# Softplus's sums and dt * x of three of six units on GpSimd, and two projections one slot earlier

## The chip, the cores and the metric

The kernel runs on one Trainium2 chip, on all 8 of its cores, and each core computes two of the 16 images; the cores exchange nothing. The metric is the device time in microseconds of the slowest core. Each core has five engines with an instruction stream of their own: TensorE (PE in the profile: matrix products, results in PSUM), VectorE (DVE), ScalarE (ACT: functions of one tensor with scale and bias), GpSimd (POOL) and SyncE (SP, which here only issues DMAs). They wait for each other on semaphores. SBUF is the working memory, PSUM holds what TensorE writes.

## The reference

Two layers run one after the other, each on the input plus what it gives (a residual). The first is a state-space layer on three orderings of the pixels (as they are, mirrored left to right, mirrored top to bottom), the second a neighbourhood attention with three window sizes. The change touches the first. Cut to what matters, for each image and ordering:

```python
xn = _ln(conv(x))                        # 32 channels, L = 1024 positions
xm, z = split(xn @ in_proj_w.T)          # 64 channels each
xc = _silu(causal_conv4(xm))
dbl = xc @ x_proj_w.T
dt = softplus(dbl[..., :2] @ dt_proj_w.T + dt_proj_b)
Bm, Cm = ...                             # 16 states each
def step(h, inp):                        # a scan over the 1024 positions
    dA = exp(dt_t[..., None] * A)
    h = dA * h + (dt_t * x_t)[..., None] * B_t[:, None, :]
    return h, einsum('bds,bs->bd', h, C_t)
y = (ys + xc * D_param) * _silu(z)
```

So softplus(v) = log(1 + exp(v)) and the product dt * x are needed for every channel and position ahead of the scan.

## The kernel before, in words

**Units and tiles.** An image and an ordering is a unit: two images by three orderings are units 0 to 5 (U or n in the code). A unit has 64 channels by 16 states, which are 1024 rows, so 8 tiles of 128 rows by 1024 positions. The 48 tiles T = 0 to 47 run through all five engines in a software pipeline; unit U has the tiles 8U to 8U + 7.

**One tile.** TensorE spreads the unit's dt over the 128 rows of a tile (`decay`, L1076) and dt * x likewise (`input`, L1056); it reads both from `stack`, three bf16 parts of dt and of dt * x. ScalarE takes the exponential of the first in place (`tile`, L1214). VectorE multiplies the second with B (`tile`, L1579) and then runs the scan of the tile before (`scan`, L1586). GpSimd multiplies the state with C (`scan`, L1735), and TensorE sums over states for two tiles at a time (`sum`, L1093), some tiles later.

**What is prepared beside the tiles.** For unit n, base = 8(n - 1) is the first tile of the unit before. Beside those tiles run: the projections `in_z` and `in_x` (both L1022), each into the same PSUM bank, so that the second waits until ScalarE has copied the first out (`front_free`); silu of z and of x on ScalarE between two table loads (L1232, L1234); the matrix product `dt` (L1028); the softplus; the product with x; and the split of both results into three bf16 parts. The softplus is written for exactness as max(v, 0) + log(1 + e), e = exp(-|v|), with a correction for the rounding of 1 + e: ScalarE gives |v|, v, e, 1 + e and log(1 + e), and VectorE does two operations on three operands and a subtraction (`sp_max` L1543, `sp_fix` L1549 and L1552) in slot base + 1, and dt * x (`dtx`, L1557) in slot base + 2. The split is `hi` (a cast on ScalarE), `rest` (the remainder, L797), `mid` (a cast of it) and `lo` (L803): of dt the `rest` is on VectorE and the `lo` on GpSimd, of dt * x the other way round. When both `lo` are there SyncE loads `stack`, which tile 8n reads first.

**What sets the order.** `schedule()` writes one list of steps for all engines. `put` appends, `at(slot, ..., lag)` hangs steps behind the tile of that number, on TensorE in that slot and on the others `lag` slots later. Each engine runs its steps strictly in this order, and in a slot T it has: TensorE decay T, the sum (odd T), input T + 1, then the hung steps; ScalarE the exponential T, then the hung steps; VectorE tile T, scan T - 1, then the hung steps; GpSimd the product of T - 1, then the hung steps. In slot 4 of a unit a gate product (L1597) is on VectorE too.

**A rule for GpSimd.** The table `AFTER_DVE` makes GpSimd's product of some tiles wait for a step of VectorE besides the scan: for unit n the product of tile base waits for the softplus, that of base + 1 for dt * x, of base + 2 for the remainder of dt, of base + 4 for both `lo`. So GpSimd stands still while VectorE runs these steps.

The buffers of the softplus are four quarters of `arena` (`sp_a`, `sp_e`, `sp_l`, `sp_u`), one set for the units 1 to 5.

Of the kernel before, what the change touches and what calls it, by code (L numbers as in the profile page):

```python
# [17 lines left out]
ALU = mybir.AluOpType  # L18
# [133 lines left out]
def schedule():  # L152
# [48 lines left out]
    for n in range(1, UNITS):  # L201
        first = TILES * (n - 2)
        base = max(first + TILES, 0)
        if n > 1:
            x_at = first + 5 - (n == 2)
# [5 lines left out]
            at(base - 1, ("dt", n), ("sp_exp", n), ("sp_log", n))  # L211
# [3 lines left out]
        at(base + 1, ("sp_max", n), ("sp_fix", n), lag=0)  # L215
        at(base + 2, ("dtx", n), lag=0)
# [143 lines left out]
PV_LAG = 8  # L360
WORK = schedule()


def after_dve():

    out = {}
    for n in range(1, UNITS):
        base = max(TILES * (n - 1), 0)
        for lag, name in enumerate(("dt", "dtx", "rest", None, "lo")):
            if name and base + lag >= 0:  # L370
                out[base + lag] = name, n
# [62 lines left out]
def program(nc, io, out_dram, planes, parts_dram, bc_dram):  # L434
    ctx = ExitStack()
    with ctx:
# [153 lines left out]
        one_e_done = sem("one_e_done")  # L590
        ln_done = sem("ln_done")
# [53 lines left out]
        at = [0]  # L645
# [131 lines left out]
        def part_of(eng, tt, item):  # L777
# [7 lines left out]
            else:  # L785
                eng.wait_ge(a_mid_done[f], I + 1)
                need(eng, qk_loaded, 16 * QK_LOADS * I)
                tt(parts[:, f, 2, :], rests[f], parts[:, f, 1, :], ALU.subtract).then_inc(a_lo_done[f], 1)

# [422 lines left out]
        def _(act):  # L1212
# [8 lines left out]
            for item in WORK["act"]:  # L1221
# [68 lines left out]
                elif name == "dt":  # L1290
# [6 lines left out]
                    A(sp_a, front, ACT.Identity, bias=w["dt_b"]).then_inc(act_read, 1)  # L1297
# [5 lines left out]
                elif name == "sp_log":  # L1303
# [4 lines left out]
                    A(sp_l, sp_e, ACT.Ln, bias=1.0).then_inc(ln_done, 1)  # L1308
                elif name == "hi":
# [103 lines left out]
        def _(dve):  # L1413
# [72 lines left out]
            for item in WORK["dve"]:  # L1486
# [50 lines left out]
                elif name == "sp_max":  # L1537

                    U = item[1]
                    dve.wait_ge(neg_done, U + 1)  # L1540
                    read_of(dve, ("dt", U))
                    sp_a, sp_e, sp_l, sp_u = sp_of[U > 0]
                    stt(sp_a, sp_a, 0.0, sp_e, ALU.max, ALU.add).then_inc(sp_w_done, 1)  # L1543
                elif name == "sp_fix":
                    U = item[1]
                    dve.wait_ge(sp_w_done, U + 1)
                    dve.wait_ge(one_e_done, U + 1)
                    sp_a, sp_e, sp_l, sp_u = sp_of[U > 0]
                    stt(sp_u, sp_u, -1.0, sp_a, ALU.add, ALU.subtract).then_inc(sp_v_done, 1)  # L1549
                    dve.wait_ge(ln_done, U + 1)  # L1550
                    dve.wait_ge(sp_v_done, U + 1)
                    tt(sp_l, sp_l, sp_u, ALU.subtract).then_inc(dt_done, 1)  # L1552
                elif name == "dtx":
                    U = item[1]
                    dve.wait_ge(dt_done, U + 1)
# [308 lines left out]
```

## Time and profile before

| | |
|---|---|
| device time, median of 3 runs | 374.31 us (374.0 to 376.11) |
| the profiled execution: its own time | 374.52 us |
| its span on the slowest core (core 6) | 372.7 us (all cores: 366.1 to 372.7) |
| PE busy | 294.8 us (79%) |
| DVE busy | 282.9 us (76%) |
| ACT busy | 212.5 us (57%) |
| POOL busy | 195.4 us (52%) |
| chain that ended last, by engine | PE 46%, DVE 27%, issue 17%, ACT 5% |

The span runs from the first to the last instruction of a core; the device time is some 2 us longer. The shares are means over stages with different limits: the first 58 us are the convolution and its normalisation, from there to 263 us run the 48 tiles, and the attention follows. Among the tiles the row of DVE in the 40 slices stands at 8 or 9 tenths from about 95 us to 230 us.

### The profile page before, as it was taken

To read this page: it belongs to the slowest core of one execution; us is meant where nothing else is said; L and a number is where in the kernel's file an instruction comes from. 1 tells how busy PE (TensorE), PEld (TensorE's weight loads), DVE (VectorE), ACT (ScalarE), POOL (GpSimd) and SP (SyncE) were. 2 spreads that over 40 slices of the span, in tenths; PEclk is the share of its full clock that TensorE was granted. 3 is DMA by queue.
4 is the path that set the end of the run, shared out by engine and by line. 5 is a ranking of instruction groups with operands and counts; after the bars stand their busy time and mean duration, and the time that the engine had idled before them with its cause. 6 is when DMAs were issued, how large, how long until landed. Compare 5 with 4: busy or idle time off the path is not lost.

```text
span 372.7 us, 4774 instructions; the slowest of 8 cores (366.1 to 372.7 us)
## 1 busy us (share of the span) xinstructions
PE 294.8 (79%) x1494; PEld 122.6 (33%) x1494; DVE 282.9 (76%) x525; ACT 212.5 (57%) x450; POOL 195.4 (52%) x182
## 2 busy tenths in 40 slices
PE   0799999967666776675877697498889989998884
PEld 0533223312110110110121131112257757965652
DVE  3423267885799989999999999998725576787883
ACT  1121486457666584675465474184442898986681
POOL 2200003575368866984865586696421755663560
PEclk9999999997885898988788879659965599996999
DMA  7759531653044704420340062002591029800001
GB/s 190 161 49 84 114 49 44 159 139 86 0 59 91 170 5 78 120 70 14 95 105 0 15 144 55 0 1 47 73 121 14 0 38 124 100 3 20 25 3 42
DMA packets 16251, 25.22 MB, mean 68 GB/s; under 512 B 3006, under 2 KB 10384, under 8 KB 16226
## 3 DMA queue, kind: packets, MB, share of 16 engines
q1 hardware_dynamic: 16082, 24.52, 35.6%
q10 hardware_dynamic: 144, 0.39, 0.4%
q8 instruction: 12, 0.20, 0.2%
q14 instruction: 13, 0.11, 0.1%
HBM read 11.92 MB, written 3.57 MB: 42 GB/s over the span
## 4 chain that ended last, share of the span: by engine, by line
PE 46%; DVE 27%; issue 17%; ACT 5%; POOL 2%; DMA 2%; ACTq 0%; DVEq 0%
DVE hs L1586 11%; PE psum L979 9%; DVE hs L1579 6%; PE psum L1144 4%; PE psum L1178 3%; PE psum L1135 3%; PE psum L1201 3%; PE psum L1093 2%; PE psum L1076 2%; PE psum L1002 2%; DMA xin<-in_x 2%; PE psum L1160 2%; DVE stack L1630 2%; PE psum L1056 2%; PE psum L924 2%
## 5 line engine op out<-in xcount | busy, mean ns | idle before, releaser
L1735 POOL TENSOR_TENSOR hs<-hs,arena 128x1024 f32<-128x1024 f32 x47 | 111.3, 2369 | 60.4 <-DVE hs L1586 21.5
L1586 DVE TENSOR_TENSOR_SCAN hs<-psum,hs 128x1024 f32<-128x1024 f32 x48 | 109.3, 2277 | 1.9 <-ACT psum L1214 1.9
L1214 ACT ACTIVATE psum<-psum,a_col 128x1024 f32<-128x1024 f32 x48 | 51.9, 1083 | 62.6 <-PE psum L1076 58.6
L1579 DVE TENSOR_TENSOR hs<-psum,arena 128x1024 f32<-128x1024 f32 x48 | 58.1, 1211 | 13.0 <-PE psum L1056 8.8
L1762 POOL TENSOR_TENSOR stack<-stack,rden 128x384 f32<-128x384 f32 (+4 forms) x50 | 34.8, 698 | 36.9 <-DVE rden L1637 36.8
L1076 PE MATMUL psum<-stack,pick_dt 96*128 96x512 bf16 x90 | 33.3, 458 | 22.6 <-DVE hs L1586 22.6
L1214 ACT ACTIVATE stack<-stack,mx 128x192 f32<-128x192 f32 (+4 forms) x100 | 41.2, 414 | 9.2 <-DVE mx L1630 9.1
L1056 PE MATMUL psum<-stack,pick_dt 96*128 96x512 bf16 x90 | 32.9, 454 | 13.3 <-DVE hs L1579 13.2
L979 PE MATMUL psum<-early 96*96 96x512 f32 x72 | 36.2, 646 | 1.9 <-DVE early L1501 1.9
L1093 PE MATMUL psum<-hs,consts 128*32 128x512 f32 x192 | 32.4, 756 | 0.1
L1630 DVE CUSTOM_DVE_ANT_0 stack<-psum,bias 128x192 f32<-128x192 f32 (+4 forms) x100 | 27.2, 308 | 5.6 <-PE psum L1160 5.3
L1178 PE MATMUL psum<-consts,stack 128*96 128x128 f32 (+4 forms) x164 | 27.9, 287 | 1.7 <-POOL stack L1762 0.7
L742 DVE COPY xz<-psum 96x512 f32<-96x512 f32 (+1 forms) x32 | 21.7, 680 | 6.8 <-PE psum L1178 6.6
L1076 PEld LDWEIGHTS psum<-stack,pick_dt 96*128 96x128 bf16 x90 | 7.3, 108 | 56.9 <-DVE hs L1586 37.7
L797 POOL TENSOR_TENSOR hs<-hs,part 128x512 f32<-128x512 f32 x1 | 1.2, 1156 | 44.3 <-ACT part L1214 44.3
L1056 PEld LDWEIGHTS psum<-stack,pick_dt 96*128 96x128 bf16 x90 | 6.6, 103 | 50.5 <-DVE hs L1579 29.4
L1144 PEld LDWEIGHTS psum<-wts,early 96*80 96x80 f32 (+4 forms) x164 | 20.0, 208 | 3.9 <-issue 3.2
L1144 PE MATMUL psum<-wts,early 96*80 96x32 f32 (+4 forms) x164 | 20.2, 283 | 0.1
L1178 PEld LDWEIGHTS psum<-consts,stack 128*96 128x96 f32 (+4 forms) x164 | 18.8, 138 | 3.9 <-issue 1.9
L979 PEld LDWEIGHTS psum<-early 96*96 96x96 f32 x72 | 11.8, 175 | 22.4 <-issue 20.4
L1214 ACT ACTIVATION_READ_ACCUMULATOR stack<-stack,mx 128x1 f32 (+3 forms) x100 | 18.9, 189 | 0.0
L1214 ACT ACTIVATE part<-arena 128x512 bf16<-128x512 f32 x20 | 12.1, 623 | 10.9 <-DVE arena L1557 8.4
(184 smaller groups left out, 487.7 us busy)
## 6 DMA issues: line engine op xcount, KB each, us to landing
arena<-bc_scratch SPq DMA_DIRECT2D x10, 512.0 KB
stack<-part SPq DMA_DIRECT2D x24, 192.0 KB, 3.0
qk_st<-parts SPq DMA_DIRECT2D x12, 192.0 KB, 6.2
hs<-parts SPq DMA_DIRECT2D x12, 192.0 KB, 6.6
xn<-xseq SPq DMA_DIRECT2D x4, 512.0 KB, 6.7
xin<-in_x SPq DMA_DIRECT2D x2, 384.0 KB, 7.2
out<-xin SPq DMA_DIRECT2D x4, 192.0 KB, 2.1
plane_scratch<-plane_scratch SPq DMA_DIRECT2D x2, 332.8 KB
```

What stands on the lines that cost most here:

```text
L979: i = nc.tensor.matmul(conv_ps[I][h][0:C, :], conv_w[:, tap, :], xpad[:, I, y0 + h * H // 2:y0 + (h + 1) * H // 2, x0:x0 + W], start=tap = ...
L1056: i = nc.tensor.matmul(dx_ps[:, columns(h)], pick_dt[:, t // 2, :], stack[:, v, 1, 2 * h + t % 2, :], start=True, stop=True)
L1076: i = nc.tensor.matmul(dt_ps[T % 2][:, columns(h)], pick_dt[:, t // 2, :], stack[:, U % 2, 0, 2 * h + t % 2, :], start=True, stop=True)
L1093: i = nc.tensor.matmul(y_ps[o:o + CB, :], sum_states[:, m, :], hs[:, (U * TILES + 2 * m + g) % RING, columns(h)], start=m == 0, stop=m == ...
L1144: m = nc.tensor.matmul(front[0:nk, index * CB:(index + 1) * CB], positions(xg[:, br, :], br, i, c), v_w[:, br, :], start=True, stop=True)
L1178: m = nc.tensor.transpose(pt_ps[0:nk, bank(I, p), o:o + nq], sc[0:nq, ring(I, p), h, at:at + nk], ident[0:nq, 0:nq])
L1214: return nc.scalar.activation(out, in_, func, **k)
L1579: tt(hs[:, T % RING, :], dx_ps, bc[:, v, 0, :], ALU.mult).then_inc(u_done, 1)
L1586: nc.vector.tensor_tensor_scan(state, dt_ps[T % 2], state, 0.0, ALU.mult, ALU.add).then_inc(scan_done, 1)
L1630: nc.vector.tensor_tensor_reduce(sc[0:nq, r, h, 0:nk], s_ps[0:nq, bank(I, p), h * SEG:h * SEG + nk], bias(br, i, h), -1.0, 3e38, ALU.add, ...
L1735: tt(state, state, bc[:, v, 1, :], ALU.mult).then_inc(hc_done, 1)
L1762: tt(e, e, rden[0:nq, r, :].rearrange("p (h o) -> p h o", o=1).to_broadcast([nq, HEADS, nk]), ALU.mult).then_inc(norm_done, 1)
```

## The change

A tuple `SP_POOL` names units 2, 4 and 5. For these units

- `sp_max`, `sp_fix` and `dtx` leave VectorE and go to GpSimd, one slot earlier in the lists. GpSimd has no operation on three operands here, so the arithmetic is cut otherwise: ScalarE takes Relu in place of a copy of v, and one more operation gives (1 + e) - 1; GpSimd then does an addition, two subtractions and the product.
- the product `dt` on TensorE, and with it the five, now six, operations of softplus on ScalarE, stand one slot earlier.
- `in_x` of units 4 and 5 stands one slot earlier, with the silus and the two table loads that hang with it (those of units 2 and 3 stay where they were).
- `AFTER_DVE` loses its entries for the softplus and dt * x of these units; those for the remainder and `lo` stay.

```diff
-            x_at = first + 5 - (n == 2)
+            x_at = first + 4 + (n == 3)
...
-            at(base - 1, ("dt", n), ("sp_exp", n), ("sp_log", n))
+            at(base - 1 - (n in SP_POOL), ("dt", n), ("sp_exp", n), ("sp_log", n))
...
-        at(base + 1, ("sp_max", n), ("sp_fix", n), lag=0)
-        at(base + 2, ("dtx", n), lag=0)
+        at(base + 1 - (n in SP_POOL), ("sp_max", n), ("sp_fix", n), lag=0)
+        at(base + 2 - (n in SP_POOL), ("dtx", n), lag=0)
...
+SP_POOL = (2, 4, 5)
...
-            if name and base + lag >= 0:
+            if name and base + lag >= 0 and not (n in SP_POOL and name in ("dt", "dtx")):
...
+        def softplus_by_pool(tt, name, U):
+            sp_a, sp_e, sp_l, sp_u = sp_of[1]
+            if name == "sp_max":
+                nc.gpsimd.wait_ge(ln_done, U + 1)
+                read_of(nc.gpsimd, ("dt", U))
+                tt(sp_a, sp_a, sp_l, ALU.add).then_inc(sp_w_done, 1)
+            elif name == "sp_fix":
+                nc.gpsimd.wait_ge(minus_done, SP_POOL.index(U) + 1)
+                tt(sp_u, sp_u, sp_e, ALU.subtract).then_inc(sp_v_done, 1)
+                nc.gpsimd.wait_ge(sp_w_done, U + 1)
+                nc.gpsimd.wait_ge(sp_v_done, U + 1)
+                tt(sp_l, sp_a, sp_u, ALU.subtract).then_inc(dt_done, 1)
+            else:
+                nc.gpsimd.wait_ge(dt_done, U + 1)
+                tt(sp_e, sp_l, xc[:, U % 3, :], ALU.mult).then_inc(dtx_done, 1)
...
-                    A(sp_a, front, ACT.Identity, bias=w["dt_b"]).then_inc(act_read, 1)
+                    A(sp_a, front, ACT.Relu if U in SP_POOL else ACT.Identity, bias=w["dt_b"]).then_inc(act_read, 1)
...
+                    if U in SP_POOL:
+                        act.wait_ge(one_e_done, U + 1)
+                        A(sp_u, sp_u, ACT.Identity, bias=-1.0).then_inc(minus_done, 1)
```

On GpSimd in the last tiles of unit 2 and the first of unit 3 (slots 23 to 28, where unit 4 is prepared) stood before: `hs<-hs,arena` the product with C (L1735), `bias` a piece of the attention's bias (L1709), L797 the remainder and L803 the `lo`:

```order
L1735 TENSOR_TENSOR hs<-hs,arena 128x1024
L1709 TENSOR_TENSOR bias<-qk_st,bias 100x100
L1735 TENSOR_TENSOR hs<-hs,arena 128x1024 x4
L797 TENSOR_TENSOR arena<-arena,part 128x512
L1735 TENSOR_TENSOR hs<-hs,arena 128x1024
L803 TENSOR_TENSOR part<-arena,part 128x512
L1735 TENSOR_TENSOR hs<-hs,arena 128x1024 x7
```

and in the changed kernel, where the product with C is L1760, the remainder L836 and the `lo` L842:

```order
L1734 TENSOR_TENSOR bias<-qk_st,bias 100x100
L1760 TENSOR_TENSOR hs<-hs,arena 128x1024
L800 TENSOR_TENSOR arena<-arena 128x512
L803 TENSOR_TENSOR arena<-arena 128x512
L806 TENSOR_TENSOR arena<-arena 128x512
L1760 TENSOR_TENSOR hs<-hs,arena 128x1024
L809 TENSOR_TENSOR arena<-arena,xz 128x512
L1760 TENSOR_TENSOR hs<-hs,arena 128x1024 x2
L836 TENSOR_TENSOR arena<-arena,part 128x512
L1760 TENSOR_TENSOR hs<-hs,arena 128x1024
L842 TENSOR_TENSOR part<-arena,part 128x512
```

Between the same products with C stand four more operations now: the softplus's three (L800 to L806) behind the product of tile 23, and dt * x (L809) behind that of tile 24.

On TensorE in slots 19 to 22 the rows before were, with L1022 for both projections (`xn,wts` is in_z of unit 4, `xn,in_xw` its in_x), L1076 the decays 20, 21 and 22, L1056 the inputs 20, 21 and 22, and L1093 the sums:

```order
L1093 MATMUL psum<-hs,consts 32x512 x4
L1056 MATMUL psum<-stack,pick_dt 128x512 x2
L1022 MATMUL psum<-xn,wts 64x512 x2
L1076 MATMUL psum<-stack,pick_dt 128x512 x2
L1056 MATMUL psum<-stack,pick_dt 128x512 x2
L1076 MATMUL psum<-stack,pick_dt 128x512 x2
L1093 MATMUL psum<-hs,consts 32x512 x4
L1056 MATMUL psum<-stack,pick_dt 128x512 x2
L1022 MATMUL psum<-xn,in_xw 64x512 x2
L1076 MATMUL psum<-stack,pick_dt 128x512 x2
```

and in the changed kernel, with L1061 for L1022, L1115 for L1076, L1095 for L1056 and L1132 for L1093:

```order
L1132 MATMUL psum<-hs,consts 32x512 x4
L1095 MATMUL psum<-stack,pick_dt 128x512 x2
L1061 MATMUL psum<-xn,wts 64x512 x2
L1115 MATMUL psum<-stack,pick_dt 128x512 x2
L1095 MATMUL psum<-stack,pick_dt 128x512 x2
L1061 MATMUL psum<-xn,in_xw 64x512 x2
L1115 MATMUL psum<-stack,pick_dt 128x512 x2
L1132 MATMUL psum<-hs,consts 32x512 x4
L1095 MATMUL psum<-stack,pick_dt 128x512 x2
L1115 MATMUL psum<-stack,pick_dt 128x512 x2
```

in_x moves ahead of decay 21, the sum and input 22, and stands one slot behind in_z; eight slots later unit 5's rows move in the same way.

## Rows read from the trace of the kernel before

**Rows 1.** Busy time by engine from tile 24 to tile 32: stretch, PE, PEld, DVE, ACT, POOL, granted clock, DMA

```profile
162.94:194.09 31.15, 22.28 (x81) 4.66 (x80) 30.96 (x24) 18.19 (x23) 21.39 (x11) 0.83 0.25 64
```

**Rows 2.** VectorE in order of time, units 4 and 5: start us, us, line

```profile
164.06 2.27 DVE L1586 TENSOR_TENSOR_SCAN hs<-psum,hs 128x1024 f32<-128x1024 f32 x1
...
169.56 0.66 DVE L1543 SCALAR_TENSOR_TENSOR arena<-arena 128x512 f32<-128x512 f32 x1
...
171.66 1.22 DVE L1579 TENSOR_TENSOR hs<-psum,arena 128x1024 f32<-128x1024 f32 x1
...
174.99 0.66 DVE L1557 TENSOR_TENSOR arena<-arena,xz 128x512 f32<-128x512 f32 x1
175.58 1.21 DVE L1579 TENSOR_TENSOR hs<-psum,arena 128x1024 f32<-128x1024 f32 x1
...
178.91 0.66 DVE L797 TENSOR_TENSOR arena<-arena,part 128x512 f32<-128x512 f32 x1
...
195.23 2.28 DVE L1586 TENSOR_TENSOR_SCAN hs<-psum,hs 128x1024 f32<-128x1024 f32 x1
...
211.33 0.74 DVE L1603 SCALAR_TENSOR_TENSOR ys<-xseq,wts,psum 96x512 f32<-96x512 f32 x1
```

**Rows 3.** GpSimd's operations by line and shape: count, busy us, mean ns, idle before

```profile
L1735 POOL TENSOR_TENSOR hs<-hs,arena 128x1024 f32<-128x1024 f32 x47 | 111.3, 2369 | 60.4 <-DVE hs L1586 21.5 <-DVE arena L1552 15.2 <-DVE arena L797 7.8
...
L797 POOL TENSOR_TENSOR arena<-arena,part 128x512 f32<-128x512 f32 x5 | 5.8, 1151 | 0.0
```

**Rows 4.** In order of time, VectorE beside a running operation of GpSimd

```profile
218.69 1.16 POOL L803 TENSOR_TENSOR part<-arena,part 128x512 bf16<-128x512 f32 x1
219.23 1.17 DVE L803 TENSOR_TENSOR part<-arena,part 128x512 bf16<-128x512 f32 x1
...
268.99 2.13 POOL L788 TENSOR_TENSOR parts<-rest,parts 96x1024 bf16<-96x1024 f32 x1 [1.17 <-ACT parts L1214]
269.20 3.00 DVE L788 TENSOR_TENSOR parts<-sq,parts 96x1024 bf16<-96x1024 f32 x1
```

**Rows 5.** In order of time, the projections that stand one slot apart, units 2 and 3

```profile
83.78 1.08 PE L1022 MATMUL psum<-xn,in_xw 128*64 128x512 f32 x4 [2.30 <-ACT xz L1214]
86.97 1.23 DVE L1579 TENSOR_TENSOR hs<-psum,arena 128x1024 f32<-128x1024 f32 x1 [1.44 <-PE psum L1093]
...
128.38 1.08 PE L1022 MATMUL psum<-xn,wts 128*64 128x512 f32 x4 [2.40 <-ACT xz L1214]
131.63 1.23 DVE L1579 TENSOR_TENSOR hs<-psum,arena 128x1024 f32<-128x1024 f32 x1 [1.37 <-PE psum L1056]
```

**Rows 6.** In order of time, slots 20 to 22 where unit 4's projections stand

```profile
149.49 0.60 PE L1056 MATMUL psum<-stack,pick_dt 96*128 96x512 bf16 x2 [0.40 <-DVE hs L1579]
151.93 0.63 ACT L1214 ACTIVATE part<-arena 128x512 bf16<-128x512 f32 x1 [1.17 <-POOL arena L797]
152.47 0.58 ACT L1214 ACTIVATE xz<-psum 128x512 f32<-128x512 f32 x1
156.30 1.21 DVE L1579 TENSOR_TENSOR hs<-psum,arena 128x1024 f32<-128x1024 f32 x1
```

**Rows 7.** TensorE in order of time, slot 27, at the lower clock

```profile
176.10 1.94 PE L1093 MATMUL psum<-hs,consts 128*32 128x512 f32 x8
177.97 1.03 PE L1056 MATMUL psum<-stack,pick_dt 96*128 96x512 bf16 x2
178.93 1.98 PE L1022 MATMUL psum<-xn,wts 128*64 128x512 f32 x4
```

**Rows 8.** In order of time, GpSimd, ScalarE and VectorE around unit 2's softplus

```profile
102.50 2.36 POOL L1735 TENSOR_TENSOR hs<-hs,arena 128x1024 f32<-128x1024 f32 x1 [0.66 <-DVE hs L1586]
...
111.78 0.63 ACT L1214 ACTIVATE part<-arena 128x512 bf16<-128x512 f32 x1 [1.85 <-DVE arena L1557]
113.70 1.09 ACT L1214 ACTIVATE psum<-psum,a_col 128x1024 f32<-128x1024 f32 x1
116.72 2.28 DVE L1586 TENSOR_TENSOR_SCAN hs<-psum,hs 128x1024 f32<-128x1024 f32 x1
```

## What the change does to the time: the prediction

> **What bounds the kernel now.** I read the busy times by stretch first. Between tile 24 and tile 32 VectorE is busy for 30.96 of 31.15 us and GpSimd for 21.39 [rows 1]: here VectorE is the bound, and GpSimd's rest is partly the waiting that the table for it asks for. Next I read VectorE in order of time. The three softplus operations of unit 4 begin at 169.56 and tile 26 follows at 171.66, 2.10 us later; dt * x begins at 174.99 and tile 27 follows at 175.58, 0.59 us later [rows 2]. So a unit's softplus takes 2.69 us out of the engine that bounds, and three units take 8.06. That is the most that can come back from the four operations. The rest of the reading asks who is late once they are gone.
>
> **What GpSimd pays, and when.** An operation of 512 columns takes it 1.15 us, the product with C 2.37 [rows 3]. For a unit it gets four of the first, 4.6 us. I count from the end of the scan of tile 23, at 164.06 + 2.27 = 166.33 [rows 2], where the product of tile 23 may start. In the new order come this product (to about 2.5), three sums (to 6.0 with the handovers), the product of tile 24 (8.4), dt * x (9.5) and the product of tile 25 (11.9), without a gap, since the scans of 24 and 25 are done by then.
>
> VectorE without softplus needs 3.33 us for a tile and a scan (171.66 to 174.99 [rows 2]), so it asks for the remainder of dt (L797) after three of them, at 10.0. dt * x is done at 9.5, so the remainder does find it done, with 0.5 us to spare. But GpSimd is then inside the product of tile 25, from which the table no longer keeps the two apart. What that means is seen in two rows: VectorE's `lo` began at 219.23 while GpSimd's had run since 218.69, and ended 0.55 after GpSimd's; in the attention VectorE's began at 269.20, GpSimd's ended at 271.12, and VectorE's only at 272.20 [rows 4]. In both VectorE did next to nothing until GpSimd was through. All four have two operands in SBUF; the tiles and scans, with one in PSUM, run beside GpSimd all the time. The remainder has two in SBUF, so I let it wait until 11.9 and end at 12.5. Before it began at 178.91, 12.6 after the same point, and ended at 13.2. Of unit 4's 2.69 us, 0.7 is left; the bounds are 0 and 2.69.
>
> **Unit 5** has the same list. From its scan's end at 195.23 + 2.28 = 197.51 VectorE has one operation more on its way (L1603, 0.74) and asks at 10.7, is held until 11.9 and is through at 12.5. Before, the operation behind the remainder began at 211.33, which is 13.8 [rows 2]. Gain 1.3, between 0.8 and 2.69.
>
> **Unit 2** has more on ScalarE and a piece of the attention's bias between GpSimd's operations (192 of 1024 columns, by the product's row some 0.45). From the product at 102.50 [rows 8]: 2.36, three sums, the piece, a product and dt * x give 112.4 with the handovers. ScalarE's cast of dt * x waits for that, and behind it stand a flip and the exponential of tile 11; from the start of this cast to the end of that exponential took 3.0 us before (111.78 to 114.79 [rows 8]). So the exponential is there at 115.4, and the scan of tile 11, which began at 116.72 and could now begin 2.1 earlier, begins at 115.4. Gain 1.3, between 0.5 and 2.69. Later `lo` may be held by GpSimd again; that lies in the 1.4 us that tile 16 waits for TensorE anyway [rows 5].
>
> The three gains are 0.7 + 1.3 + 1.3 = 3.3 of 8.06.
>
> **The projections.** in_x of units 4 and 5 now follows in_z by one slot, in the same PSUM bank. ScalarE's copy that frees the bank stands behind its second cast, and this waits for GpSimd's remainder: for unit 4 the cast begins at 151.93 after a wait for GpSimd, and the copy ends at 152.47 + 0.58 = 153.05, while TensorE is through with input 21 at 150.09 [rows 6]. It would stand still for 3.0 us, and decay 21, the sum and input 22 wait behind in_x. Units 2 and 3 have their projections one slot apart already, and there TensorE waits 2.30 and 2.40 us, and VectorE 1.44 and 1.37 us a slot later [rows 5]. The trace doesn't show the wait for the two places that change, so I bound it. At TensorE's upper clock (2.4 GHz) tile 16 began 3.25 after the held projection [rows 5]; the same 3.25 from 153.1 puts tile 22 at 156.35, against 156.30 [rows 6]: nothing lost, since `lo` fills VectorE's time there. At the lower (1.2 GHz) a projection takes 1.98, a sum to the end of the input behind it 2.9, a decay as an input 1.03 [rows 7], which puts tile 22 at 159.0: 2.7 lost. I take 1.4, from the two rows that show the thing itself. Unit 5's place repeats unit 4's: the remainder, product, remainder on GpSimd, cast and copy follow each other in the same way. Twice 1.4 is 2.8 lost.
>
> The moved group of ScalarE (two loads, silus) delays the exponential of tile 22 by some tenths, which lies inside these bounds. The sixth operation of ScalarE in each unit runs before GpSimd is through with its product, so it costs nothing. Unit 2's `dt` goes ahead of decay 7 on TensorE while VectorE has the normalisation's product to do; I cost it at nothing, at most a product of its size, 1.1 [rows 5]. The DMAs of `stack` are issued as `lo` ends, no later than before in units 4 and 5 and some tenths later in unit 2, and TensorE's own queue reaches tile 16 later than they land.
>
> **The sum.** 374.52 (the profiled execution) - 3.3 + 2.8 = 374.0; the median of the runs shown is 374.31, 0.2 below that execution, which gives 373.8.
>
> Two rules of the Trainium skill bear on this. GpSimd's row is 1.15 us where VectorE's has 0.66 [rows 2, 3], 1.7 times. "GPSIMD Engine Reference", section 4.1 (Engine selection), advises against elementwise work there, at about twice VectorE's time for two operands; by that an operation would be 1.32, the four of a unit 0.7 longer, units 4 and 5 later by as much, and the sum 375.2. The row decides, and the rule only adds to the upper end.
>
> **The rivals.**
> Slower: TensorE falls to the lower clock in both held places. For it: 3.0 us of standing still, longer than in rows 5, and slot 27 shows what the lower clock costs after a quiet stretch [rows 7]. Against it: after 2.30 and 2.40 us the projections ran 1.08, the upper level [rows 5]. It costs 2.7 twice, so 374.3 - 3.3 + 5.4 = 376.4, slower from the point where the two together exceed 5.2. "TensorE: Matmul & The Clock Gate", Part 1, says that "the default state is throttled, and activity releases the throttle"; by that rule this is the case that comes. No run here yet shows it at these two places.
> Faster: the clock holds in both places and `lo` hides the rest, so the waits cost 0.1 to 0.5 each: 374.3 - 3.3 + 0.6 = 371.6. For it the arithmetic for the upper clock above.
> All of it: VectorE isn't held beside GpSimd, and ScalarE isn't held in unit 2, so 8.06 comes back less 2.8: 369.0. Against it rows 4, and unit 2's chain.
> The change doesn't do what it says: GpSimd is 0.5 us slower than I counted and the remainder waits for dt * x too. Then VectorE waits for the same product of GpSimd in units 4 and 5 or slips in ahead of it; 374 to 375, inside the forecast.
>
> **How the numbers follow.** The forecast, most of the gain given back, has 0.48 with the last rival in it, and its own range is 372.4 to 376.1; slower 0.20; faster with the clock held 0.26; all of it 0.06. A measurement of this kernel tells 0.5%, 1.9 us, from no change. So faster 0.32, same 0.48, slower 0.20. The range of 370.4 to 376.8 leaves out most of the case in which all comes back, and the far end of the slow one.
>
> **What would show it.** In the changed profile: GpSimd without a gap from the product of tile 23 to that of tile 25; VectorE's remainder of units 4 and 5 taking 2 us and 1 us more than its 0.66, ending 0.55 after a product of GpSimd; the cast of dt * x on ScalarE in unit 2 waiting for GpSimd, and the scan of tile 11 for ScalarE; in_x of units 4 and 5 on TensorE waiting about 3 us for ScalarE, and tiles 22 and 30 on VectorE waiting for TensorE. Tile 24 would then begin later against tile 16 than before, tile 32 later by some 0.7 against tile 24, and tile 40 earlier. If the remainders take 0.66 beside GpSimd the first step is wrong; if tiles 22 and 30 wait for nothing, the second; a time under 372 or over 376 says the same.

## The result: 0.6% slower, and the profile after

Over 21 runs of each kernel, before and after in turn, the changed kernel takes 377.77 us in the median and the kernel before 375.65; the ratio is 1.0058 with a 95% interval of 1.0037 to 1.0079, which is 1.4 to 3.0 us slower. Medians are over all runs, ratios and intervals over those in which neither half of the chip ran clearly longer at a lower clock; the profiled executions of after and e5 are not among these, so what is read from them is told with its range over all 8 cores. The prediction said 373.8 (370.4 to 376.8), with no change as the likeliest case. The kernel before stood at 374.31 in the three runs that the prediction had, and stands at 375.65 here, so 1.3 of the 4.0 us between 373.8 and 377.77 are not the change's. The profiled execution of after took 378.44 us; its lines below are those of core 1, the slowest.

The page of the changed kernel: busy time by engine, the chain that ended last, and VectorE's tile (L1602) among the groups:

```profile
PE 295.6 (79%) x1494; PEld 122.0 (32%) x1494; DVE 279.3 (74%) x513; ACT 214.2 (57%) x453; POOL 210.3 (56%) x194
...
PE 52%; DVE 16%; issue 11%; POOL 10%; ACT 8%; DMA 2%; ACTq 0%; DVEq 0%; POOLq 0%
...
L1602 DVE TENSOR_TENSOR hs<-psum,arena 128x1024 f32<-128x1024 f32 x48 | 58.0, 1209 | 20.1 <-PE psum L1095 16.0
```

VectorE is busy 3.6 us less (its operations that left are 8.0; its five remainders take 6.9 where they took 3.3, as two of them are held, see below) and GpSimd 14.9 more, but TensorE rose from 46% of the chain to 52%, and the tiles now wait 16.0 us for TensorE's `input`, 8.8 before. The stretch of tiles 24 to 32, beside [rows 1]:

```profile
167.50:199.90 32.40, 21.20 (x80) 4.05 (x80) 30.35 (x20) 18.91 (x25) 26.21 (x15) 0.84 0.25 62
```

The stretch is 1.25 us longer than before, although VectorE has 0.6 us less to do in it: before it stood still for 0.2 us, now for 2.05. The granted clock of TensorE is nearly the same in both, 0.83 and 0.84: it is at its lower level for part of this stretch in either kernel, and what counts is who waits for TensorE at that time.

One core's stretch is one sample. The table gives the time from the start of one tile on VectorE to the start of another, from the trace of each core of the profiled execution; mean over the 8 cores, range in brackets for the whole.

| tiles | 8-16 | 20-24 | 24-28 | 28-32 | 32-36 | 36-40 | 8-40 |
|---|---|---|---|---|---|---|---|
| before | 33.2 | 14.9 | 16.6 | 14.6 | 18.5 | 15.7 | 130.0 (128.6-131.3) |
| after | 32.8 | 16.4 | 16.0 | 16.8 | 16.8 | 15.5 | 130.9 (129.3-134.0) |
| e1 in_x alone | 33.5 | 17.0 | 16.6 | 17.0 | 18.5 | 15.3 | 134.4 (133.1-135.3) |
| e2 in_z early | 32.6 | 14.7 | 16.0 | 14.6 | 16.7 | 15.8 | 127.0 (126.1-128.4) |
| e3 guard | 32.7 | 16.4 | 14.5 | 19.4 | 15.3 | 20.4 | 135.4 (133.5-136.9) |
| e4 both | 33.4 | 14.7 | 14.5 | 16.0 | 15.2 | 20.4 | 130.8 (129.6-132.3) |
| e5 busy | 33.2 | 16.1 | 16.0 | 17.9 | 16.8 | 15.8 | 132.3 (130.0-135.8) |
| e6 control | 33.5 | 14.9 | 16.6 | 14.7 | 18.7 | 15.6 | 130.5 (129.5-131.1) |
| e7 without unit 2 | 33.4 | 14.7 | 16.0 | 14.6 | 16.7 | 15.8 | 127.9 (127.3-128.8) |
| e8 in_z of unit 3 | 32.5 | 14.7 | 16.0 | 14.6 | 16.8 | 15.8 | 127.0 (124.9-129.4) |
| e9 load later | 30.9 | 14.7 | 16.0 | 15.0 | 16.7 | 15.7 | 125.6 (124.9-127.5) |
| e10 no shift | 35.7 | 14.7 | 17.3 | 14.5 | 18.0 | 16.5 | 133.3 (132.4-133.7) |

In tiles 16 to 20 every kernel takes 16.6. Read the first two lines: the change wins 0.4, 0.6 and 1.7 us where the softplus left VectorE (8-16, 24-28, 32-36) and loses 1.5 and 2.2 where in_x moved (20-24, 28-32).

The first of these places in the changed kernel, in order of time (start us, us, engine, line, what waited for what), with in_x L1061, decay L1115, sum L1132, input L1095:

```profile
153.89 0.63 ACT L1253 ACTIVATE part<-arena 128x512 bf16<-128x512 f32 x1 [0.26 <-POOL arena L836]
154.43 0.58 ACT L1253 ACTIVATE xz<-psum 128x512 f32<-128x512 f32 x1
155.06 1.97 PE L1061 MATMUL psum<-xn,in_xw 128*64 128x512 f32 x4 [2.67 <-ACT xz L1253]
156.97 1.03 PE L1115 MATMUL psum<-stack,pick_dt 96*128 96x512 bf16 x2
157.93 1.94 PE L1132 MATMUL psum<-hs,consts 128*32 128x512 f32 x8
159.80 1.03 PE L1095 MATMUL psum<-stack,pick_dt 96*128 96x512 bf16 x2
160.87 1.23 DVE L1602 TENSOR_TENSOR hs<-psum,arena 128x1024 f32<-128x1024 f32 x1 [2.56 <-PE psum L1095]
```

and the second, for unit 5:

```profile
184.80 0.62 PE L1095 MATMUL psum<-stack,pick_dt 96*128 96x512 bf16 x2 [3.00 <-DVE hs L1602]
...
187.25 0.63 ACT L1253 ACTIVATE part<-arena 128x512 bf16<-128x512 f32 x1 [2.97 <-POOL arena L836]
187.78 0.58 ACT L1253 ACTIVATE xz<-psum 128x512 f32<-128x512 f32 x1
188.41 1.97 PE L1061 MATMUL psum<-xn,in_xw 128*64 128x512 f32 x4 [3.00 <-ACT xz L1253]
...
193.30 1.22 DVE L1602 TENSOR_TENSOR hs<-psum,arena 128x1024 f32<-128x1024 f32 x1 [1.87 <-PE psum L1095]
```

The chain is as [rows 6] let expect: ScalarE's cast waits for GpSimd's remainder, behind it stands the copy that frees the bank, and in_x waits 2.67 and 3.00 us for it. What differs is what follows. From in_x on TensorE runs at 1.2 GHz in the first place: 1.97 for the projection that took 1.08 in [rows 5], 1.94 for the sum. So tile 22 begins 5.81 us after in_x and not 3.25. This is the dearest of the eight cores. In all 16 such places (two on each core) in_x or the sum behind it has at least part of its time at the lower level, and the tile begins 4.5 to 5.8 us after in_x; but on five cores in_x of unit 4 still takes 1.08 and the clock falls only behind it.

VectorE's remainder (L836) of unit 4 beside GpSimd's product (L1760) behind dt * x (L809):

```profile
179.49 1.27 POOL L809 TENSOR_TENSOR arena<-arena,xz 128x512 f32<-128x512 f32 x1
180.72 2.35 POOL L1760 TENSOR_TENSOR hs<-hs,arena 128x1024 f32<-128x1024 f32 x1
181.06 2.55 DVE L836 TENSOR_TENSOR arena<-arena,part 128x512 f32<-128x512 f32 x1
```

It takes 2.55 us instead of 0.66 and ends 0.54 after the product, as in [rows 4]. In unit 5 it takes 2.18. Over the cores it is 2.08 to 2.55 and 1.65 to 2.20.

In unit 2 ScalarE waits for GpSimd, and scan 11 (L1609) for ScalarE:

```profile
111.98 0.63 ACT L1253 ACTIVATE part<-arena 128x512 bf16<-128x512 f32 x1 [2.07 <-POOL arena L809]
...
113.89 2.09 ACT L1253 ACTIVATE psum<-psum,a_col 128x1024 f32<-128x1024 f32 x2
...
115.01 2.29 DVE L1609 TENSOR_TENSOR_SCAN hs<-psum,hs 128x1024 f32<-128x1024 f32 x1 [0.91 <-ACT psum L1253]
```

On this core there is a third such place. In both kernels in_z of unit 3 stands right behind its in_x and waits some 2.4 us for the same kind of copy ([rows 5]). In before it took 1.08 us on all 8 cores, and so it does here on seven, but not on core 1:

```profile
127.73 1.98 PE L1061 MATMUL psum<-xn,wts 128*64 128x512 f32 x4 [2.41 <-ACT xz L1253]
...
133.60 1.22 DVE L1602 TENSOR_TENSOR hs<-psum,arena 128x1024 f32<-128x1024 f32 x1 [4.62 <-PE psum L1095]
```

Tile 16 begins 5.87 us after it instead of the 3.25 of [rows 5], and tiles 8-16 take 35.5 us on this core against 31.9 to 33.2 on the other seven. In after and e2 to e5, which all have unit 2's softplus on GpSimd with the shifts, this in_z is at the lower level on 5 of 40 cores (35.4 or 35.5 us each time); in before, e1, e6 and e7 on none of 32. Whether unit 2's move brings it on is not shown by so few.

### The profile page after: what moved, and what is told of

Read it like the earlier page. It is cut to its first block, busy times and chain, and to the rows that moved or that the text cites. A ratio compares the mean times of both kernels' runs of the same rounds, so it can differ in the third digit from the quotient of the medians.

```text
span 376.6 us, 4771 instructions; the slowest of 8 cores (364.1 to 376.6 us)
## 1 busy us (share of the span) xinstructions
PE 295.6 (79%) x1494; PEld 122.0 (32%) x1494; DVE 279.3 (74%) x513; ACT 214.2 (57%) x453; POOL 210.3 (56%) x194
## 4 chain that ended last, share of the span: by engine, by line
PE 52%; DVE 16%; issue 11%; POOL 10%; ACT 8%; DMA 2%; ACTq 0%; DVEq 0%; POOLq 0%
PE psum L1018 9%; DVE hs L1609 6%; POOL hs L1760 5%; PE psum L1183 4%; PE psum L1132 4%; PE psum L1115 3%; PE psum L1217 3%; PE psum L1174 3%; PE psum L1240 3%; PE psum L1061 3%; PE psum L1095 2%; DVE hs L1602 2%; ACT psum L1253 2%; PE psum L1041 2%; PE psum L1199 2%
## 5 line engine op out<-in xcount | busy, mean ns | idle before, releaser
L1760 POOL TENSOR_TENSOR hs<-hs,arena 128x1024 f32<-128x1024 f32 x47 | 111.7, 2378 | 49.0 <-DVE hs L1609 26.5
L1609 DVE TENSOR_TENSOR_SCAN hs<-psum,hs 128x1024 f32<-128x1024 f32 x48 | 109.3, 2278 | 2.4 <-ACT psum L1253 2.4
L1602 DVE TENSOR_TENSOR hs<-psum,arena 128x1024 f32<-128x1024 f32 x48 | 58.0, 1209 | 20.1 <-PE psum L1095 16.0
L1115 PE MATMUL psum<-stack,pick_dt 96*128 96x512 bf16 x90 | 33.4, 460 | 20.5 <-DVE hs L1609 20.5
L1095 PE MATMUL psum<-stack,pick_dt 96*128 96x512 bf16 x90 | 31.6, 438 | 12.7 <-DVE hs L1602 12.7
L1132 PE MATMUL psum<-hs,consts 128*32 128x512 f32 x192 | 32.4, 759 | 0.1
L836 POOL TENSOR_TENSOR hs<-hs,part 128x512 f32<-128x512 f32 x1 | 1.2, 1153 | 43.5 <-ACT part L1253 43.5
L1115 PEld LDWEIGHTS psum<-stack,pick_dt 96*128 96x128 bf16 x90 | 7.0, 106 | 56.2 <-DVE hs L1609 35.4
L1095 PEld LDWEIGHTS psum<-stack,pick_dt 96*128 96x128 bf16 x90 | 6.5, 101 | 48.7 <-DVE hs L1602 26.1
L1253 ACT ACTIVATE part<-arena 128x512 bf16<-128x512 f32 x20 | 12.2, 624 | 15.8 <-POOL arena L809 6.6
L1018 PEld LDWEIGHTS psum<-early 96*96 96x96 f32 x72 | 11.8, 175 | 22.4 <-issue 20.4
```

The lines of the kernel that those rows point to most:

```text
L1018: i = nc.tensor.matmul(conv_ps[I][h][0:C, :], conv_w[:, tap, :], xpad[:, I, y0 + h * H // 2:y0 + (h + 1) * H // 2, x0:x0 + W], start=tap = ...
L1095: i = nc.tensor.matmul(dx_ps[:, columns(h)], pick_dt[:, t // 2, :], stack[:, v, 1, 2 * h + t % 2, :], start=True, stop=True)
L1115: i = nc.tensor.matmul(dt_ps[T % 2][:, columns(h)], pick_dt[:, t // 2, :], stack[:, U % 2, 0, 2 * h + t % 2, :], start=True, stop=True)
L1132: i = nc.tensor.matmul(y_ps[o:o + CB, :], sum_states[:, m, :], hs[:, (U * TILES + 2 * m + g) % RING, columns(h)], start=m == 0, stop=m == ...
L1253: return nc.scalar.activation(out, in_, func, **k)
L1602: tt(hs[:, T % RING, :], dx_ps, bc[:, v, 0, :], ALU.mult).then_inc(u_done, 1)
```

## The experiments

The theory: the change's gain is real, some 3 us, and the moved in_x costs more than it, because TensorE stands still there and then works at its lower clock. The rivals: the loss comes from GpSimd's longer list, or from VectorE's held remainder.

**e1: in_x alone,** the kernel before with one line of the change.

```diff
-            x_at = first + 5 - (n == 2)
+            x_at = first + 4 + (n == 3)
```

> The kernel before with one part of the change alone: in_x of units 4 and 5 (with its silus and table loads) one slot earlier; softplus and dt * x stay on VectorE and dt in its old slot. Theory (the move of in_x is what makes the change slow: TensorE held about 3 us behind ScalarE's copy, then at its lower clock): tiles 20 to 22 and 28 to 30 become 1.3 to 2.9 us longer, tiles 22 and 30 wait 1.2 to 2.8 us for TensorE, and the whole is 3 to 4 us slower than before, ratio 1.008 to 1.011. Rival (the move costs nothing by itself, the loss comes from GpSimd's longer list): ratio 0.998 to 1.002, tiles 22 and 30 wait under 0.3.

Measured 379.96 us, ratio 1.0118 (1.0080 to 1.0155), a little above the theory's range. Without any softplus on GpSimd tiles 20-24 and 28-32 become 2.1 and 2.4 us longer. The rival falls: the move costs by itself more than the whole change.

**e2: in_z one slot earlier as well,** on the changed kernel, so that two slots lie between the projections again.

```diff
-            at(first + 3 + 3 * (n == 3), ("in_z", n))
+            at(first + 3 + 3 * (n == 3) - (n > 3), ("in_z", n))
```

> The changed kernel with in_z of units 4 and 5 one slot earlier too, so that in_x again stands two slots behind it and ScalarE's copy that frees the bank stands ahead of the casts that wait for GpSimd. Theory (the held in_x is the loss): TensorE no longer waits 3 us ahead of in_x, the waits of tiles 22 and 30 on VectorE fall from 1.2 to 2.8 us to under 0.5, and 3 to 4 us come back: ratio to the kernel before 0.994 to 0.998. Rival (TensorE's clock falls in this stretch whether it is held or not, or GpSimd's longer list sets the end): the waits go but tiles 24 and 32 begin no earlier, ratio to before 1.003 to 1.008.

Measured 373.66 us, ratio 0.9881 (0.9839 to 0.9924), more than either expected. The same place in its trace (core 3, the slowest):

```profile
147.84 0.58 ACT L1253 ACTIVATE xz<-psum 128x512 f32<-128x512 f32 x1
...
151.31 1.98 PE L1061 MATMUL psum<-xn,in_xw 128*64 128x512 f32 x4
...
154.01 1.07 PE L1132 MATMUL psum<-hs,consts 128*32 128x512 f32 x8
...
157.13 1.21 DVE L1602 TENSOR_TENSOR hs<-psum,arena 128x1024 f32<-128x1024 f32 x1
```

The copy is through 2.89 us before in_x starts, in_x waits for nothing, and neither does tile 22; on all 8 cores tiles 22 and 30 wait for nothing. in_x runs at the lower clock on this core too, but it starts in time and the sum behind it is at the upper one. Where in_x is held (after, e1, e3), it or the sum has part of its time at the lower level at all 48 places, and the tile waits 1.2 to 4.2 us; where in_x stands as early but is not held (e2 and, below, e4, e6, e7), this is so at 38 of 64 places, and the tile waits at most 0.1. So the lower clock costs here only where TensorE is late with in_x. That standing still brings the clock down fits these counts, but they don't show it alone: the clock is often down in these slots without the hold. ScalarE's silus and table loads, which moved with in_x, stay moved in e2, so they are not the loss. Tiles 8-40 take 127.0, 3.9 less than after and 3.0 less than before: the gain of the softplus's move stands once the hold is gone.

**e6: the control,** the kernel before with in_x and in_z both one slot earlier and no softplus on GpSimd.

```diff
-            x_at = first + 5 - (n == 2)
-            at(first + 3 + 3 * (n == 3), ("in_z", n))
+            x_at = first + 4 + (n == 3)
+            at(first + 3 + 3 * (n == 3) - (n > 3), ("in_z", n))
```

> The kernel before with in_z and in_x of units 4 and 5 both one slot earlier; softplus and dt * x stay on VectorE and dt in its old slot. Theory (what the in_z edit gained is the softplus's move, no longer covered by the hold): as fast as before, ratio 0.997 to 1.003. Rival (the projections in these slots are better in themselves, whatever becomes of softplus): 0.988 to 0.994.

Measured 375.49 us, ratio 0.9942 (0.9899 to 0.9986), between the two expectations. Its tiles are those of before (130.5 against 130.0), so the moves of the projections give nothing there, and all of e2's 3.0 belongs to the softplus's move. But the ratio is clear of 1, about half of e2's gain in device time; what it shows must lie outside the tiles. Busy times from 250 to 360 us, in the attention, which no kernel here changes: first this run (core 0), then before (core 6):

```profile
250.00:360.00 110.00, 96.66 (x860) 64.17 (x852) 80.63 (x327) 79.04 (x272) 58.85 (x71) 0.94 0.36 48
```

```profile
250.00:360.00 110.00, 101.27 (x793) 65.82 (x788) 76.30 (x311) 75.05 (x257) 56.98 (x68) 0.85 0.36 48
```

The granted clock is 0.94 in the one and 0.85 in the other, and the cores of before alone go from 0.85 to 0.95 in this window. From the start of tile 47 to the end a core takes 107.9 to 117.0 us, in before (109.0 to 117.0) as in the others; in e6 seven cores take 110.5 to 110.8. Why the clock was higher there is open. A ratio of whole runs carries this; the table of tiles doesn't. So the steps below are read from the tiles.

**e5: TensorE kept at work while it is held.** The changed kernel, with the decay that comes next anyway done four times more (8 products) ahead of in_x of units 4 and 5.

```diff
+                    if name == "in_x" and item[1] in (4, 5):
+                        T = TILES * (item[1] - 2) + 5
+                        need(pe, scan_done, T - 1)
+                        for k in range(4):
+                            for h in range(2):
+                                nc.tensor.matmul(dt_ps[T % 2][:, columns(h)], pick_dt[:, T % TILES // 2, :], stack[:, T // TILES % 2, 0, 2 * h + T % 2, :], start=True, stop=True)
```

> The changed kernel in which TensorE runs the decay of the next tile four times more (its result is the same) ahead of the held in_x of units 4 and 5, so that it works for some 2.3 of the 3 us in which it stood still. Theory (the clock makes the held place dear: at the lower clock everything behind in_x takes twice as long): in_x takes 1.08 us and the sum behind it 1.07 instead of 1.98 and 1.94, the waits of tiles 22 and 30 fall from 1.2 to 2.8 us to under 0.5, and 2.5 to 4 us come back: ratio to before 0.990 to 0.997. Rival (the length of the hold itself makes it dear, not the clock): the waits stay at 1.2 or more, ratio 1.003 to 1.008.

Measured 377.02 us, ratio 0.9979 (0.9928 to 1.0030), between the two expectations. The two places part. Unit 4 on core 2 (the added products are L977, in_x is L1067, the sum L1138, the tile L1608):

```profile
153.25 1.90 PE L977 MATMUL psum<-stack,pick_dt 96*128 96x512 bf16 x8 [1.24 <-DVE hs L1615]
155.08 1.08 PE L1067 MATMUL psum<-xn,in_xw 128*64 128x512 f32 x4
...
156.62 1.07 PE L1138 MATMUL psum<-hs,consts 128*32 128x512 f32 x8
...
158.27 1.23 DVE L1608 TENSOR_TENSOR hs<-psum,arena 128x1024 f32<-128x1024 f32 x1 [0.34 <-PE psum L1101]
```

and unit 5 on the same core:

```profile
184.98 3.59 PE L977 MATMUL psum<-stack,pick_dt 96*128 96x512 bf16 x8 [1.59 <-DVE hs L1615]
188.50 1.98 PE L1067 MATMUL psum<-xn,in_xw 128*64 128x512 f32 x4
...
193.16 1.23 DVE L1608 TENSOR_TENSOR hs<-psum,arena 128x1024 f32<-128x1024 f32 x1 [3.75 <-PE psum L1101]
```

In unit 4 the clock stays up on seven of the eight cores, and tile 22 begins 3.19 us after in_x, waiting 0.34. There tiles 20-24 take 15.7 against 16.4 after and 14.7 in e2. The products themselves delayed in_x by some 0.5 (the copy was through at 154.61). So of the 1.7 us at this place the lower clock is at least 0.7, and about 1.2 if the delay is added back; the rest is the hold. On core 1 the same products ran at the lower clock (3.59 us, in_x 1.98), and tiles 20-24 took 18.7. In unit 5 this is so on all 8 cores: the products took 3.6 instead of 1.90, delayed in_x by some 2 us and made tiles 28-32 1.1 us longer than in after. On the core shown TensorE had stood for 2.5 us ahead of the last `input` as well, but that this made the difference is not shown. The expectation holds for unit 4 on seven cores and misses the rest. The ratio decides nothing here: it lies below that of after, while tiles 8-40 are 1.4 us longer, so it carries what lies outside the tiles, as in e6.

**e3 and e4: no product beside VectorE's remainder.** GpSimd's product of tile base + 1 waits for the remainder (not that of base + 2); e3 on the changed kernel, e4 on e2.

```diff
-                out[base + lag] = name, n
+                out[base + lag - (n in SP_POOL and name == "rest")] = name, n
```

> The changed kernel with GpSimd's product of tile base + 1 (9, 25, 33) waiting for VectorE's remainder of dt, in place of the product of base + 2, so that the remainder does not run beside a product. Theory (a remainder with two operands in SBUF stands still while GpSimd runs): the remainder of units 4 and 5 takes 0.66 us again instead of 2.55 and 2.18, tiles 24 to 28 and 32 to 36 become 1 to 2 us shorter; but GpSimd's own remainder comes some 1.1 us later, so in_x of unit 5 and tile 30 are held longer by as much, and the whole gains only 1 to 2 us against the changed kernel: ratio to before 1.000 to 1.003. Rival (the remainder was late for another reason, a wait for dt * x): it still takes over 1.5 us or waits as long, ratio 1.005 or more.

> The changed kernel with both edits: in_z of units 4 and 5 one slot earlier, and GpSimd's product of tile base + 1 waiting for VectorE's remainder. Theory: both losses go, and of the 8.06 us that leave VectorE 5 to 6 come back: ratio to before 0.984 to 0.990. Rival (VectorE isn't the bound in these stretches any more, TensorE's clock or GpSimd's chain to the next unit's stack is): no better than in_z alone, 0.994 to 1.000.

Measured: e3 380.05 us, ratio 1.0122 (1.0083 to 1.0162); e4 374.09 us, ratio 0.9961 (0.9933 to 0.9990). e3 misses its expectation, which let it gain 1 to 2 us against the changed kernel; it is slower than that by its ratio and by 4.5 us in tiles 8-40. The step itself does what it should; in e3 the remainder takes 0.67 on all cores, but in_x of unit 5 is held for 5.3 us on all cores (on core 1 5.31, after: 3.00), since GpSimd's own remainder comes later:

```profile
179.56 0.67 DVE L836 TENSOR_TENSOR arena<-arena,part 128x512 f32<-128x512 f32 x1
...
187.33 1.98 PE L1061 MATMUL psum<-xn,in_xw 128*64 128x512 f32 x4 [5.31 <-ACT xz L1253]
```

In e4, where nothing is held, the stall moves on to `lo`. First GpSimd, then VectorE on the same core (core 5), unit 5:

```profile
218.63 2.33 POOL L1760 TENSOR_TENSOR hs<-hs,arena 128x1024 f32<-128x1024 f32 x1
220.93 1.15 POOL L842 TENSOR_TENSOR part<-arena,part 128x512 bf16<-128x512 f32 x1
```

```profile
210.16 0.66 DVE L836 TENSOR_TENSOR arena<-arena,part 128x512 f32<-128x512 f32 x1
...
218.64 3.99 DVE L842 TENSOR_TENSOR part<-arena,part 128x512 bf16<-128x512 f32 x1
```

VectorE's `lo`, 0.66 when alone, stands through two operations of GpSimd and ends 0.55 after the second; on the eight cores of e4 it takes 3.45 to 4.01. Against e2 tiles 24-28 and 32-36 win 1.5 each, 28-32 and 36-40 lose 1.4 and 4.6. My theory of 5 to 6 us fell and the rival's range holds: in these kernels the remainder's stall is a debt that GpSimd's list collects later. So VectorE's held remainder is a real wait, but taking it away gains nothing here. "SBUF — State Buffer" of the Trainium skill, section "Who interferes with whom", says that a VectorE instruction with two SBUF inputs contends with a GpSimd instruction that reads SBUF, and that the port pair they share is an exclusive lock. The 0.66 against 2.55 agree; the 3.99 go further, as the waiting instruction didn't get in between two of GpSimd's.

**e7: without unit 2,** on e2.

```diff
-SP_POOL = (2, 4, 5)
+SP_POOL = (4, 5)
```

> The changed kernel with in_z of units 4 and 5 one slot earlier (as in the run with in_z alone, ratio 0.9881) and only units 4 and 5 in SP_POOL: unit 2's softplus and dt * x are on VectorE again. Theory (unit 2's move gains 0.5 to 1.3 us, since ScalarE waits for GpSimd there): tiles 8 to 16 become 0.5 to 1.3 us longer, ratio to before 0.989 to 0.993. Rival (unit 2's move costs, since its tile 16 was later on one core): 0.984 to 0.988.

Measured 373.00 us, ratio 0.9927 (0.9898 to 0.9957). Tiles 8-16 take 33.4 against 32.6 in e2, the others the same: unit 2 gains 0.8 in these two executions.

**e10: the move to GpSimd without the shifts:** the four operations on GpSimd, and in_x, dt and the steps of softplus in the slots of before; on the changed kernel.

```diff
-            x_at = first + 4 + (n == 3)
+            x_at = first + 5 - (n == 2)
...
-            at(base - 1 - (n in SP_POOL), ("dt", n), ("sp_exp", n), ("sp_log", n))
+            at(base - 1, ("dt", n), ("sp_exp", n), ("sp_log", n))
...
-        at(base + 1 - (n in SP_POOL), ("sp_max", n), ("sp_fix", n), lag=0)
+        at(base + 1, ("sp_max", n), ("sp_fix", n), lag=0)
-        at(base + 2 - (n in SP_POOL), ("dtx", n), lag=0)
+        at(base + 2, ("dtx", n), lag=0)
```

> The changed kernel without its shifts: units 2, 4 and 5 have the four operations on GpSimd, but in_x, dt and the GpSimd steps stand in the slots that the kernel before had. Theory (without the shift VectorE's remainder asks before dt * x is done): the remainder of units 4 and 5 waits 2 to 4 us for GpSimd, tiles 24 to 28 take 17 to 19 us instead of 16.0, tiles 20 to 22 take 8.1 as before, and what the hold cost is lost here instead: ratio to before 1.000 to 1.010. Rival (the shift buys nothing, GpSimd is in time anyway): tiles 24 to 28 stay at 16.0, ratio 0.988 to 0.994.

Measured 378.51 us, ratio 1.0059 (1.0038 to 1.0080). dt * x and the remainder of unit 4, on core 0:

```profile
179.85 1.26 POOL L809 TENSOR_TENSOR arena<-arena,xz 128x512 f32<-128x512 f32 x1
...
181.21 0.69 DVE L836 TENSOR_TENSOR arena<-arena,part 128x512 f32<-128x512 f32 x1 [3.36 <-POOL arena L809]
```

VectorE waits 3.36 us for GpSimd, tiles 24-28 take 17.3 and 8-16 35.7; tiles 20-24 and 28-32 lose nothing. So the shifts, taken together, are needed for the gain (no run takes them apart), and what was wrong was to move in_x without in_z. That this run costs as much as the change is a coincidence of two different losses.

**e8 and e9: the hold that was there before.** in_z of unit 3 stands right behind its in_x, and tile 16 waits for it ([rows 5], 1.37). e8 is e2 with this in_z in slot 10; e9 also issues the load of unit 4's xn two slots later.

```diff
-            at(first + 3 + 3 * (n == 3) - (n > 3), ("in_z", n))
+            at(first + 2 + (n == 2), ("in_z", n))
...
-            at((8, 12, 18)[n - 3], ("xn4", n), lag=0)
+            at((8, 14, 18)[n - 3], ("xn4", n), lag=0)
```

> The run with in_z alone (units 4 and 5, ratio 0.9881), and unit 3's in_z as well three slots ahead of its in_x (slot 10, before it stood in slot 14 right behind in_x). Theory (the same hold stands at tile 16, behind ScalarE's silu and table loads): the wait of tile 16 for TensorE, 1.37 to 4.6 us, goes, 1 to 2 us come back, ratio to before 0.983 to 0.986. Rival (VectorE's place is taken by the next wait, or in_z now waits for its own load in slot 10): 0.987 to 0.992.

> The run with in_z of unit 3 in slot 10 (ratio 0.9883; its tiles 8 to 16 took 30.7 to 31.5 us on three cores and 32.2 to 34.5 on five), and the load of unit 4's xn two slots later, behind the loads of stack of unit 2 instead of ahead of them. Theory (on the slower cores the loads of stack share the DMA engines with this 512 KB load and land late, and tile 16 waits for them): tiles 8 to 16 take 30.7 to 31.7 us on all cores, 1 us comes back on the slowest core, ratio to before 0.980 to 0.987. Rival (stack is late for another reason): the spread of 30.7 to 34.5 stays, ratio 0.986 to 0.992.

Measured: e8 371.81 us, ratio 0.9883 (0.9828 to 0.9937), the rival's range; e9 371.46 us, ratio 0.9866 (0.9839 to 0.9893). In e8 tiles 8-16 took 30.7 to 34.5; on the core with 34.5 (core 5) the loads of `stack` were issued behind that of xn and tile 16 waited for them:

```profile
112.80 0.59 SPq L903 DMA_DIRECT2D xn<-xseq  x1
...
120.10 4.60 SPq L923 DMA_DIRECT2D stack<-part  x4
...
128.30 1.01 PE L1095 MATMUL psum<-stack,pick_dt 96*128 96x512 bf16 x2 [4.26 <-DMA stack<-part]
129.41 1.22 DVE L1602 TENSOR_TENSOR hs<-psum,arena 128x1024 f32<-128x1024 f32 x1 [3.71 <-PE psum L1095]
```

In e9 (core 0) `stack` goes first, is issued in 2.66 us, and tile 16 waits 0.41:

```profile
123.93 2.66 SPq L923 DMA_DIRECT2D stack<-part  x4
126.70 0.59 SPq L903 DMA_DIRECT2D xn<-xseq  x1
129.95 1.23 DVE L1602 TENSOR_TENSOR hs<-psum,arena 128x1024 f32<-128x1024 f32 x1 [0.41 <-PE psum L1095]
```

Tiles 8-16 now take 30.7 to 31.3 on all cores, as the theory had it; the ratio of 0.9866 lies in both expected ranges and would not decide it. By the interval e9 is faster than both kernels, by 1.1 to 1.6% against before; that it is faster than e2 is shown by the tiles (125.6 against 127.0 in one execution on 8 cores), not by the ratios.

## Why the prediction was wrong, point by point

- **The gains (3.3) came out well in sum, in part by luck.** e2 against before gives 3.0 among the tiles: unit 4 0.6 (predicted 0.7), unit 5 1.8 (1.3), unit 2 0.6, or 0.8 by e7 (1.3). Remainders of 2.55 and 2.18 us, the cast of unit 2 and scan 11 behind it came as described. Unit 2 was over-sized, unit 5 under-sized, and the two errors nearly cancel.
- **The step that failed is the price of the two held places.** "I take 1.4, from the two rows that show the thing itself": the two rows have TensorE at the upper clock, and the places that were to come had not. They cost 1.7 and 2.2 against e2 (3.9 instead of 2.8), in e1 2.1 and 2.4 against before. The bounds of 0 and 2.7 held, and the arithmetic for both levels was right: 3.19 us from in_x to tile 22 where the clock stayed up (worked out: 3.25), 5.81 where it was down throughout (159.0 - 153.1, which is 5.9). The rival at the lower clock had 5.4 for the two places, too much, as in most of them only a part of the queue ran at the lower level. The choice inside the bounds was wrong, and with it the weight of 0.20 for the rival that named the lower clock. "TensorE: Matmul & The Clock Gate" of the Trainium skill, Part 1, says that activity releases the throttle, and the forecast gave that too little weight. It agrees with e5's unit 4, where on seven cores work in the held time kept in_x at 1.08; in e5's unit 5, where TensorE was at the lower level already, in_x behind the same work still took 1.64 to 1.98.
- **What the sum would have been.** -3.0 + 3.9 = +0.9 among the tiles, in the mean over cores; measured +1.4 to +3.0 for the slowest core. The mean and the slowest part here: over the runs behind the ratio the cores of after span 370.5 us in the mean and the slowest 375.8, those of before (the 55 such runs beside the experiments) 370.1 and 374.1, which is 0.4 and 1.7 more. So most of the rest is a wider spread between cores. In the profiled execution the slowest core is the one whose unit 3 fell to the lower clock, 2.3 us or more behind the others in tiles 8-16; the forecast took that place as it stood in [rows 5], with 1.4. The attention's granted clock also differs between cores and executions (e6). How much of the spread is the one and how much the other no run here settles.
- **The GpSimd term.** The softplus's operations took 1.26 us, not the 1.15 of [rows 3], which had a bf16 operand beside the f32 one:

```profile
L836 POOL TENSOR_TENSOR arena<-arena,part 128x512 f32<-128x512 f32 x5 | 5.8, 1157 | 0.0
...
L803 POOL TENSOR_TENSOR arena<-arena 128x512 f32<-128x512 f32 x3 | 3.8, 1266 | 0.0
```

 That is 1.9 times VectorE's 0.66, near the factor of about two that "GPSIMD Engine Reference", section 4.1 (Engine selection), of the Trainium skill gives for operations with two inputs; the row chosen was the wrong one, by 0.1 each. Four operations make 0.4 us. That would fit the remainder of unit 5 (2.18 us where 1.8 was worked out), but not that of unit 4 (2.55 where 2.5 was); no run tests this.
- **The marks named ahead.** Tile 24 begins later against 16 (33.0 against 31.4 us), tile 40 earlier against 32 (32.3 against 34.1), tiles 22 and 30 wait for TensorE on all cores. Tile 32 against 24 was to be later by 0.7 and is by 1.6: the same mis-sized term. The loads of `stack` were to land before TensorE reaches tile 16; on two of the eight cores its `input` waits for them, 0.79 and 0.87 us (0.35 and 0.67 before), which e9 takes up.

## What to carry to other kernels

When a step is moved up, look at what its buffer waits for in the new slot: here two slots between producers of one PSUM bank were worth more than three softplus units, and moving both producers kept the gain. Price a stall of TensorE at the lower clock, and count what stands behind it in its queue; even rows of that very place are one sample, as unit 3's in_z shows, which ran at the upper level on all 8 cores before and at the lower on one after. A guard that frees one operation from GpSimd only helps if GpSimd's next operations don't collide with the following one.

## What the runs showed of the hardware that was not expected

- VectorE's `lo` with two SBUF operands, 0.66 us alone, stood 3.99 us through two operations of GpSimd in a row (e4; 3.45 to 4.01 on its cores), so back to back work on GpSimd starves it, not only delays it by one.
- The same 8 products in a held time ran in 1.90 us with in_x at 1.08 behind them in unit 4 on seven cores, and in 3.59 us with in_x at 1.98 on the eighth and, on the core shown, in unit 5 (e5). Filling a wait helped where TensorE was still at the upper clock; where it wasn't, it delayed in_x by some 2 us.
- With in_x held, it or the sum behind it had part of its time at the lower level at 48 of 48 places (after, e1, e3), without the hold at 38 of 64 (e2, e4, e6, e7); a tile waited 1.2 us or more for it at every held place and at most 0.1 at the others.
- The attention stage, the same in all kernels, had a granted clock of 0.94 on one core and 0.85 on another; the time from tile 47 to the end goes from 107.9 to 117.0 us with it.
